# The first batch of x in two transfers, with the first half projected ahead of the second half's transposes

### What does this kernel compute?

```python
def _L0_conv_ref(x, W_theta, b_theta, W_phi, b_phi, W_g, b_g, W_out, b_out):
    b, h, w, c = x.shape                    # 4, 32, 32, 256
    n = h * w
    xf = x.reshape(b, n, c)
    theta = xf @ W_theta + b_theta          # to 32 columns each
    phi = xf @ W_phi + b_phi
    g = xf @ W_g + b_g
    scores = jnp.einsum('bnf,bmf->bnm', theta, phi)
    attn = jax.nn.softmax(scores, axis=-1)
    attn_out = jnp.einsum('bnm,bmf->bnf', attn, g)
    out = attn_out @ W_out + b_out
    return x + out.reshape(b, h, w, c)

x = _L0_conv_ref(x, ...)
t = _to_tokens(x)
t = t + _L1_attn_ref(_ln_t(t), ...)
t = t + _L1_ffn_ref(_ln_t(t), ...)
```

### What does the change do?

The first batch of x comes in two transfers of four token tiles each, with a semaphore for each. TensorE waits for the first, transposes it, waits for the weights, and projects the first half; then it waits for the second transfer, transposes that, and projects the second half. ScalarE's and VectorE's programs are as they were.

```diff
@@ semaphores
-        x_loaded, t_loaded, weights_loaded, ... = map(
+        x_loaded, x_half_loaded, t_loaded, weights_loaded, ... = map(
@@ block.sync
-            sp.dma_start(xin[:], x_tok[0]).then_inc(x_loaded, 16)
+            sp.dma_start(xin[:, 0:HT, :], x_tok[0][:, 0:HT, :]).then_inc(x_half_loaded, 16)
+            sp.dma_start(xin[:, HT:TILES, :], x_tok[0][:, HT:TILES, :]).then_inc(x_loaded, 16)
             sp.wait_ge(weights_loaded, 16 * SMALL_A)
@@ pe_batches
                 if not two:
-                    pe.wait_ge(x_loaded, 16)
-                    transposes(xin, None, 0, xt_ready, range(4), 0)
-                    pe.wait_ge(weights_loaded, 16 * SMALL_A)
-                    for i in range(2):
-                        projection(0, i)
+                    for half in range(2):
+                        pe.wait_ge((x_half_loaded, x_loaded)[half], 16)
+                        for c in range(CC):
+                            for i in range(HT):
+                                last = tr(ps[:, 2 * half + c, i * P:(i + 1) * P], xin[:, half * HT + i, c * P:(c + 1) * P], ident[:])
+                            last.then_inc(xt_ready, 1)
+                        if half == 0:
+                            pe.wait_ge(weights_loaded, 16 * SMALL_A)
+                            projection(0, 0)
+                    projection(0, 1)
                 if one:
                     if not two:
                         keep_busy(20, 7)
```

More of the change, by code:

```diff
@@ L203, in hybrid_kernel @@
         w2_merged = sb("w2_merged", [P, FJ, B, C])
-        x_loaded, t_loaded, weights_loaded, small_loaded, w_loaded, stored = map(
-            sem, ["x_loaded", "t_loaded", "weights_loaded", "small_loaded", "w_loaded", "stored"])
+        x_loaded, x_half_loaded, t_loaded, weights_loaded, small_loaded, w_loaded, stored = map(
+            sem, ["x_loaded", "x_half_loaded", "t_loaded", "weights_loaded", "small_loaded", "w_loaded", "stored"])
         kept_hi, kept_lo, xc_loaded = [[sem(f"{name}{half}") for half in range(2)]
```

### What did one profiled run look like?

How to read it: one execution, slowest core, us unless ns; L and a number is a source line. 1 busy time by engine, 2 the same in 40 slices (tenths; PEclk the granted TensorE clock), 3 DMA queues, 4 the chain that set the end, 5 groups by cost and what they waited for, 6 DMA issues and landing times.

```text
span 604.2 us, 10069 instructions
## 1 busy us (share of the span) xinstructions
PE 571.7 (95%) x3608; PEld 446.1 (74%) x3608; DVE 424.8 (70%) x1072; ACT 283.5 (47%) x519; POOL 116.7 (19%) x106
## 2 busy tenths in 40 slices
PE   5999999999999999899999989999999999999994
PEld 4847874968738688477786864447999999999993
DVE  3786766898668986789513753598569779779747
ACT  3165565355653565632654234434444444444441
POOL 3300500006000060000501000005541541541500
PEclk9998999999999999999999999998999999999998
DMA  5602200151000120000882138940202023023001
GB/s 182 235 1 84 75 1 2 50 212 35 0 0 0 63 94 0 1 1 33 219 238 100 44 139 303 415 187 2 71 2 104 21 85 104 24 81 104 30 6 69
DMA packets 18458, 51.60 MB, mean 85 GB/s; under 512 B 2765, under 2 KB 5488, under 8 KB 15353
## 3 DMA queue, kind: packets, MB, share of 16 engines
q1 hardware_dynamic: 17320, 50.94, 24.3%
q10 hardware_dynamic: 1104, 0.23, 0.2%
HBM read 37.53 MB, written 12.58 MB: 83 GB/s over the span
## 4 chain that ended last, share of the span: by engine, by line
PE 78%; DVE 12%; ACT 5%; issue 3%; DMA 1%; DVEq 0%; ACTq 0%; SPq 0%; POOL 0%
PE ps L1238 30%; PE ps L1585 15%; PE ps L1543 5%; PE ps L1495 5%; PE ps L1345 2%; PE ps L1553 2%; PE ps L1266 2%; PE ps L1470 2%; PE ps L1279 2%; PE ps L1288 2%; DVE q_t L765 2%; DVE neg_halves L783 2%; PE ps L1307 2%; DVE x_t L821 1%; DVE xn_lo L709 1%
## 5 line engine op out<-in xcount | busy, mean ns | idle before, releaser
L637 ACT ACTIVATE h_hi<-ps,b_now 128x512 fp32r<-128x512 f32 x64 | 44.1, 688 | 81.9 <-PE ps L1238 81.9
L1132 DVE TENSOR_TENSOR h_lo<-h_f,h_hi 128x512 fp32r<-128x512 f32 x64 | 47.4, 740 | 44.9 <-ACT h_f L640 44.9
L1585 PE MATMUL ps<-w_hi,h_hi 128*128 128x256 f32 x256 | 72.3, 282 | 0.6 <-issue 0.6
L1585 PE MATMUL ps<-w_hi,h_lo 128*128 128x256 f32 x256 | 72.4, 283 | 0.0
L1585 PE MATMUL ps<-w_lo,h_hi 128*128 128x256 f32 x256 | 72.4, 283 | 0.0
L460 POOL TENSOR_TENSOR xb<-xc,b_now 128x256 f32<-128x256 f32 x32 | 37.1, 1190 | 141.7 <-DVE xc L991 141.7
L783 DVE TENSOR_REDUCE neg_halves<-ps 128x1 f32<-128x512 f32 x64 | 40.0, 684 | 21.3 <-PE ps L1266 21.1
L1238 PE MATMUL ps<-xc_hi,w_hi 128*128 128x512 f32 x128 | 51.5, 403 | 0.4 <-DVE idle L980 0.4
L1585 PEld LDWEIGHTS ps<-w_hi,h_hi 128*128 128x128 f32 x256 | 48.9, 191 | 3.8 <-issue 1.0
L1238 PE MATMUL ps<-xc_lo,w_hi 128*128 128x512 f32 x128 | 51.1, 399 | 0.0
L1585 PEld LDWEIGHTS ps<-w_lo,h_hi 128*128 128x128 f32 x256 | 48.9, 191 | 2.4
(11 more groups left out here) (225 smaller groups left out, 1299.2 us busy)
## 6 DMA issues: line engine op xcount, KB each, us to landing
tv_slots<-in_L_ffn_tv_W_dram SPq DMA_DIRECT2D x13, 1024.0 KB, 7.9
xin<-in_x_dram SPq DMA_DIRECT2D x4, 1024.0 KB, 4.9
t<-in_x_dram SPq DMA_DIRECT2D x4, 1024.0 KB, 6.0
normal_t<-xn_hi SPq DMA_DIRECT2D x8, 512.0 KB, 4.0
normal_t<-xn_lo SPq DMA_DIRECT2D x8, 512.0 KB, 4.3
xc_hi<-normal_t SPq DMA_DIRECT2D x8, 512.0 KB, 4.9
xc_lo<-normal_t SPq DMA_DIRECT2D x8, 512.0 KB, 5.6
out_dram<-res SPq DMA_DIRECT2D x7, 512.0 KB, 3.5
```

What stands on the lines that cost most here:

```text
L637: nc.scalar.activation(h_hi[:, j, :], ps[:, j % 2, :], ACT.Relu, bias=b1_now[:, half, j:j + 1])
L1132: nc.vector.tensor_tensor(h_lo[:, j, :], h_f32[:, j % 2, :], h_hi[:, j, :].bitcast(F32), ALU.subtract).then_inc(h_split, 1)
L1585: last = mm(ps[:, 4 + 2 * half + i // 2, (i % 2) * C:(i % 2 + 1) * C], hs[:, j, tok], ws[:, j, :], start=(j == 0 and k == 0 and i % 2 == 0 ...
```

### How fast was the old version?

| | before |
|---|---|
| median of 3 runs | 606.29 us (606.02 to 606.37) |
| profiled execution, its time | 606.0 us |
| profiled execution, span | 604.2 us |
| TensorE (PE) busy | 571.7 us, 95% |
| VectorE (DVE) busy | 424.8 us, 70% |
| ScalarE (ACT) busy | 283.5 us, 47% |
| chain that ended last | PE 78%, DVE 12%, ACT 5%, issue 3%, DMA 1% |

### Faster or slower?

The edit hardly moved the run time (+0.32%).

| | before | after |
|---|---|---|
| median, us (9 runs each) | 605.96 (605.18 to 606.37) | 607.60 (607.29 to 608.16) |
| ratio, with its 95% interval | | 1.0032 (1.0023 to 1.0041) |
| profiled execution: time / span, us | 606.0 / 604.2 | 607.84 / 606.1 |
| TensorE's first transpose starts, us | 6.07 | 5.19 |
| first projection's four records take, us | 1.94 | 3.70 |

What follows compares the result with a forecast made beforehand. The prediction took the serial start chain, up to the stack copies at 15.97 us, as the bound: 16.3 us at fast pace plus 1.2 for half pace gives 17.5, 1.5 late, carried in full to 607.6 us, range 606.2 to 608.7.

Steps and rivals of the forecast that it cites:

- Earlier start: At the kernel's start: TensorE begins near 4.5 us instead of 6.07, 1.6 us earlier, as it waits only for half of x.
- the landing time of 512 KB: First transfer of x: 3.5 us from issue to landing, so the first half lands near 4.4 us.
- The way to an unchanged time: Start chain: full pace before first projection, landing at 4.1 us; chain ends at 15.9, kernel 606.2 us; within 0.2% had 0.38.
- First projection 3.69 us behind the first transpose: Start chain: the distance from first transpose to first projection stays as before, 3.69 us, so the projection starts at 8.2 us.
- Half pace: First projection: after eight transposes and some 1.6 us idle, most of it runs at half pace, 1.2 us more or so.
- Series of the second half: After the first projection: transposes 0.5, copies 1.5, projection 1.8, activations 2.1 us in series; end at 16.3 us, 0.3 later.
- Carried to the end in full: From the stack copies at 15.97 us to the kernel's end: any shift there, 1.5 us late, reaches the end whole.

### Why was the prediction right, and where its terms were not?

**The main cause.** The kernel is 1.64 us slower (607.60 against 605.96 us) because the new order leaves TensorE idle for 1.76 us after only eight transposes, so that it runs the first projection at half pace (3.70 us instead of 1.94), and because the second half's transposes, copies and projection now follow it in series (1.72 us). The earlier start gives 0.88 us back, and the first score is 2.60 us late (21.77 against 19.17 us). With the new order alone, x still in one transfer, the first score came 3.51 us late and the kernel took 608.54 us against 605.74; with the two transfers alone, in the old order, it came 0.70 us early and the kernel took 604.93.

**Earlier start: right in sign, nearly twice too large.** The forecast was 1.6 us; TensorE started at 5.19 instead of 6.07 us, 0.88 earlier. The step that failed is the landing time of 512 KB, taken from late stores (3.5 us), the shortest on the page of before: other transfers of 512 KB took 4.0 to 5.6 us there. The first half landed 4.3 us after its issue, where the whole megabyte had taken 5.12: half the bytes saved 0.9 us. The Trainium skill, "DMA: Bandwidth & Descriptors", section "Anatomy of one DMA", gives a transfer issued from GpSimd a fixed part of about 2.0 us that doesn't shrink with its size. These were issued from SyncE, and the trace agrees in kind: halving the bytes came nowhere near halving the time. It doesn't separate a fixed part, as the second half was issued 0.44 us behind the first and was in flight beside it. The way to an unchanged time, 606.2 us, asked for a landing at 4.1 us and full pace ahead of the first projection; the landing was at 5.06 us, and the pace was half.

**First projection 3.69 us behind the first transpose: right.** It was 3.70 us (5.19 to 8.89). That stretch is made of four transposes, a load of ScalarE's function table (1.28 us) and ScalarE's two copies, none of which the change shortens.

**Half pace: right, undersized.** The forecast was 1.2 us more, on the thought that part of the projection would be quick. All of it was slow: 3.70 us for four records that took 1.94. With ten filler transposes (of the identity matrix, their result unused) in the idle 1.76 us the same records took 1.93 us in two executions, and 2.45 in a third, where the pace came up later; with TensorE at work from 1.6 us on, 1.93. With the new order and x in one transfer they took 3.70 us again. So this term was 1.76 us, and it is the missing work ahead of the projection that causes it. TensorE didn't lose a pace that it had: the eight transposes ahead of the idle time still started 0.21 us apart, twice the 0.11 us of full pace. The Trainium skill, "TensorE: Matmul & The Clock Gate", Part 1, says of the clock that "the default state is throttled, and activity releases the throttle". The traces agree: before, transposes start 0.21 us apart up to 9.29 us and 0.11 us apart later on, and the first entry of the trace's clock record, full clock, stands at 9.27 us; in the changed kernel it stands at 12.70 us. The windows of the profile print 1.00 ahead of it as well, and don't show this.

**Series of the second half: right, slightly too large.** The forecast for a first projection at full pace was 0.3 us late, that is 1.9 us lost by putting the second half in series against the 1.6 gained. In the changed kernel the term is 2.60 + 0.88 - 1.76 = 1.72 us, and ScalarE's wait of 1.76 us between the two halves is where it shows. With ten filler transposes and a quick first projection it was 1.6 us: the first projection started 1.04 us earlier than before (8.72 against 9.76 us), and the first score came 0.56 us late. With TensorE at work from 1.6 us on, the first score came only 0.12 us late, but 0.50 us of that were gained by quicker transposes ahead of the first projection.

**Carried to the end in full: wrong.** The forecast took a delay of the stacks as a delay of the whole kernel. The stacks were done 2.62 us late (18.59 against 15.97), where 1.5 had been forecast, but the profiled execution is only 1.8 us longer (607.84 against 606.0 us). About 0.7 us came back at the start of the FFN, near 413 us, where before TensorE had sat idle for 0.58 us and now doesn't. The same 0.7 us came back with the two transfers alone and with the new order alone, in which a stretch of half granted clock falls at the same place in the work as in the changed kernel. That this place is what ends the wait is a reading of the traces; what sets it stays open.

**The number was right in part by luck.** The forecast of 607.6 us equals the median because errors of both signs met. The start gain was 0.7 us too large and the pace loss 0.6 too small, the series term 0.2 too large, so the stacks came 1.1 us later than forecast; 0.7 us given back weren't foreseen. The remaining 0.4 us lie in the starting point, for which three executions gave 606.29 us where nine gave 605.96, and in the spread of single executions about their medians.

### What carries over to other kernels?

Before a serial chain is cut into halves, ask whether the second half's work had been hidden behind the first half's copies: here eight transposes ran for free while ScalarE loaded its table, and moving them behind the projection put them, two copies and a projection in a row, while the gap that they left, 1.76 us after less than 2 us of work, kept TensorE from its full pace. Take the earlier transfer and leave the order alone: in this kernel that alone was 0.8 us faster (604.93 against 605.74 us). And forecast the landing of a smaller transfer from one in the same stretch, not from another part of the kernel.

### What did the runs show of the hardware that was not expected?

- Where a half-clock stretch falls later goes with the time at which full clock is first granted, both by the trace's clock record. Fillers are transposes of the identity matrix ahead of the first projection; times are us from the span's start.

| kernel, profiled execution | full clock from | half-clock stretch near 50 from | first FFN matmul | half-clock stretch there from |
|---|---|---|---|---|
| before | 9.27 | 46.82 | 412.17 | 412.04 |
| two transfers alone | 9.29 | 46.84 | 411.47 | 412.06 |
| new order alone | 13.73 | 51.28 | 415.66 | 416.50 |
| both (after) | 12.70 | 50.24 | 414.82 | 415.47 |
| both, ten fillers, 607.63 us | 10.47 | 48.02 | 413.84 | 413.25 |
| both, ten fillers, 604.86 us | 8.16 | none | 411.18 | 410.93 |
| both, ten fillers, 605.20 us | 8.26 | none | 411.45 | 411.03 |
| both, fillers from 1.6 us on | 4.53 | none | 410.84 | 410.71 |

- Where the stretch near 50 us comes, it begins 37.5 us behind the first full clock, in all five traces. In the three executions without it the kernel gained about 1.6 us on the kernel before in that place, against the 2.60 under study. One and the same program showed both. Without it, full clock had come by 8.26 us, and with it at 9.27 us or later; why it comes or doesn't stayed open.
- With fillers the executions of one program spread over 3 to 4.6 us (604.9 to 608.3, and 604.6 to 609.2), where those of the changed kernel lay within 0.9 us. But fillers aren't needed for it: with the new order alone six executions spread over 2.6 us (608.17 to 610.73). A median of such a kernel says little; the first 20 us of its trace say what the edit did.
